# Rounding all four full blocks, and folding a duo by an accumulating DMA

**Profiler page.** How to read it: one execution, slowest core, us unless ns; L and a number is a source line. 1 busy time by engine, 2 the same in 40 slices (tenths; PEclk the granted TensorE clock), 3 DMA queues, 4 the chain that set the end, 5 groups by cost and what they waited for, 6 DMA issues and landing times.

```text
span 1736.8 us, 35120 instructions
## 1 busy us (share of the span) xinstructions
PE 1699.4 (98%) x7037; PEld 1312.2 (76%) x7037; DVE 1553.0 (89%) x4777; ACT 1362.2 (78%) x4710; POOL 1501.6 (86%) x791
## 2 busy tenths in 40 slices
PE   2999999999999999999999999999999999999999
PEld 1777777777777777777777777777777777777774
DVE  3799999999999999999999999999999999999983
ACT  2788788878778778877887878878877877887783
POOL 7798999998989989989999899999999987877774
PEclk9999999999999999999999999999999999999999
DMA  4222122122122122122122122212212212212200
GB/s 102 87 82 65 59 81 72 51 81 81 42 80 82 44 79 81 45 79 81 51 73 81 60 63 81 70 53 81 75 49 81 81 43 76 79 42 75 79 1 1
DMA packets 87282, 115.79 MB, mean 67 GB/s; under 512 B 15752, under 2 KB 37576, under 8 KB 87257
## 3 DMA queue, kind: packets, MB, share of 16 engines
q1 hardware_dynamic: 78242, 110.57, 20.0%
q0 software_dynamic: 8192, 4.21, 1.5%
q10 hardware_dynamic: 823, 0.75, 0.1%
HBM read 107.22 MB, written 8.26 MB: 66 GB/s over the span
## 4 chain that ended last, share of the span: by engine, by line
PE 97%; POOL 2%; issue 0%; ACT 0%; DMA 0%; DVE 0%; ACTq 0%; POOLq 0%
PE inner L884 27%; PE inner L882 27%; PE inner L883 27%; PE maps_sum L809 6%; PE maps_sum L822 2%; PE maps_sum L826 2%; PE maps_sum L823 2%; POOL embedded L376 1%; PE maps_sum L804 1%; PE inner L954 1%; PE inner L863 1%; POOL scaled L390 0%; PE inner L947 0%; PE inner L942 0%; PE maps_sum L793 0%
## 5 line engine op out<-in xcount | busy, mean ns | idle before, releaser
L541 ACT ACTIVATE scaled<-inner,fields 128x128 f32<-128x128 f32 x4096 | 1110.7, 382 | 283.5 <-PE inner L884 260.0
L390 POOL TENSOR_TENSOR scaled<-scaled 128x2048 f32<-128x2048 f32 (+2 forms) x384 | 1149.2, 2993 | 132.2 <-DVE scaled L732 108.5
L732 DVE SCALAR_TENSOR_TENSOR scaled<-inner,fields,scaled 128x128 f32<-128x128 f32 x4096 | 1132.6, 345 | 114.5 <-PE inner L884 82.7
L882 PE MATMUL inner<-filter_high,maps_low 128*128 128x512 f32 x2048 | 839.5, 410 | 1.1 <-DVE maps_low L685 1.0
L884 PE MATMUL inner<-filter_high,maps_high 128*128 128x512 f32 x2048 | 809.4, 395 | 0.0
L883 PE MATMUL inner<-filter_low,maps_high 128*128 128x512 f32 x2048 | 807.2, 394 | 0.0
L882 PEld LDWEIGHTS inner<-filter_high,maps_low 128*128 128x128 f32 x2048 | 385.8, 188 | 114.9 <-issue 24.3
L883 PEld LDWEIGHTS inner<-filter_low,maps_high 128*128 128x128 f32 x2048 | 386.4, 189 | 97.8 <-issue 14.8
L884 PEld LDWEIGHTS inner<-filter_high,maps_high 128*128 128x128 f32 x2048 | 385.3, 188 | 90.5
L376 POOL DMA_INDIRECT embedded<-in_tbl,ids_all x256 | 247.7, 967 | 68.7 <-issue 48.1
L673 DVE TENSOR_TENSOR pairs<-pairs,spread 128x1280 f32<-128x1280 f32 x126 | 186.9, 1483 | 0.0
(11 more groups left out here) (85 smaller groups left out, 511.4 us busy)
## 6 DMA issues: line engine op xcount, KB each, us to landing
pairs<-wrapped_fields SPq DMA_DIRECT2D x313, 256.0 KB, 4.4
repeated<-wrapped_fields SPq DMA_DIRECT2D x63, 256.0 KB, 2.9
wrapped_fields<-early_t SPq DMA_DIRECT2D x126, 64.0 KB
embedded<-in_tbl,ids_all POOLq DMA_INDIRECT x256
top<-in_W_top SPq DMA_DIRECT2D x2, 256.0 KB, 8.2
top<-in_W_top SPq DMA_DIRECT2D x1, 512.0 KB, 6.4
pairs<-wrapped_fields ACTq DMA_DIRECT2D x2, 256.0 KB, 4.7
ids_all<-in_ids SPq DMA_DIRECT2D x1, 112.0 KB, 2.3
```

The source lines that it names most:

```text
L390: nc.gpsimd.tensor_tensor(tiles[:, :, 0:width], tiles[:, :, 0:width], tiles[:, :, width:2 * width], ALU.add).then_inc(folded, 1)
L541: last = nc.scalar.activation(scaled[:, duo, a, at:at + MAPS], s_banks[a][:, c * MAPS:(c + 1) * MAPS], ACT.Copy, scale=fields[:, par, j, i ...
L732: nc.vector.scalar_tensor_tensor(out=acc, in0=v_banks[step % 2 * 2 + a][:, c * MAPS:(c + 1) * MAPS], scalar=fields[:, par, duo * 2 + a, h: ...
L882: nc.tensor.matmul(y[:, :], low, filter1_high[:, cols], start=True, stop=False)
```

**Old kernel.**

| | before |
|---|---|
| median of three runs | 1736.94 us |
| the profiled execution, its own time | 1738.54 us |
| the profiled execution, span in the trace | 1736.8 us |
| TensorE busy | 1699.4 us (98%) |
| VectorE busy | 1553.0 us (89%) |
| GpSimd busy | 1501.6 us (86%) |
| ScalarE busy | 1362.2 us (78%) |
| granted TensorE clock | 0.999 |
| DMA queue q1 (hardware): packets, MB, share of 16 engines | 78242, 110.57 MB, 20.0% |
| DMA queue q0 (software): packets, MB, share of 16 engines | 8192, 4.21 MB, 1.5% |
| chain that ended last, by engine | TensorE 97%, GpSimd 2% |

**Task.**

```python
e = jnp.stack([tbl_f[ids[:, f]] for f in range(32)], axis=1)      # b, 32 fields, 32 wide (d)

def _cin_forward(inputs, filters):
    x0 = inputs
    prev = inputs
    outs = []
    for W in filters:                                              # (1, 32*32, 128), (1, 32*128, 128)
        z = jnp.einsum('bhd,bmd->bhmd', x0, prev)
        b, h, m, d = z.shape
        z = z.reshape(b, h * m, d)
        cur = jnp.einsum('bpd,pn->bnd', z, W[0])
        cur = jax.nn.relu(cur)
        prev = cur
        outs.append(cur)
    return jnp.sum(jnp.concatenate(outs, axis=1), axis=-1)         # b, 256

h = jnp.concatenate([z, dense_ctx], axis=1)
h = jnp.maximum(h @ W_top1 + b_top1, 0.0)
h = jnp.maximum(h @ W_top2 + b_top2, 0.0)
y = h @ W_top3
```

**Modification.** All four full blocks are split into a rounded part and a rest (`ROUNDED = 0`), so ScalarE rounds and VectorE subtracts four blocks instead of two, and the plain fp32 matmuls of groups 1 to 63 are replaced by three fp32r matmuls per block; the rounded parts are contracted after step 4. To make room in SBUF, two tensors of the start now lie in `total`. The fold of a duo is made in another way: the order in which ScalarE fills `scaled` is turned, VectorE's chain goes to column 1024, the upper half of `scaled` except its first 128 columns is added to the lower half by a DMA that accumulates, those 128 columns are added by GpSimd, and the folds of width 512, 256 and 128 are made one duo later. After the first duo of a group GpSimd waits until VectorE has made the rests. ScalarE waits for the transfer and for the folds region by region. The last duo is folded by GpSimd alone. VectorE pools the last group's total during step 7 instead of step 5.

```diff
@@ -44,6 +44,11 @@
 GATHERS, AHEAD = FIELDS // (GROUPS_OF_BT * 2), FIELDS // 2
 
 
+REGIONS = (2, 3, 1, 0)
+UPPER = 1024
+FOLDED_FOR = {0: 1, 2: 2, 3: 4}
+
@@ -54,15 +59,15 @@
 
 PAIRS_AFTER = [0, 2]
 
-ROUNDED = 2
-FULL_AFTER, HIGH_AFTER, RESTS_AFTER, LAST_CONTRACT_AFTER = 4, 5, 5, 6
+ROUNDED = 0
+FULL_AFTER, HIGH_AFTER, RESTS_AFTER, LAST_CONTRACT_AFTER = 4, 4, 5, 6
 REPEAT_AFTER = [0, 2]
 LAST_COPIES, ROUND_AFTER, REST_AFTER = 3, 3, 3
 
 FILTER_REST, PAIR_REST = 1, 2
 HALF = COLS // 2
 EARLY_AFTER, TURN_AFTER, TURNED_AFTER = 0, 1, 2
-FIELDS_AFTER, MAPS_AFTER, SPLIT_AFTER, POOL_MAPS_AFTER, POOL_TOTAL_DURING = 4, 6, 6, 7, 5
+FIELDS_AFTER, MAPS_AFTER, SPLIT_AFTER, POOL_MAPS_AFTER, POOL_TOTAL_DURING = 4, 6, 6, 7, 7
 
...
@@ -142,6 +143,11 @@
 
         scaled = sb("scaled", [P, 2, 2, S_FILLS * COLS])
         total = sb("total", [P, 2, COLS])
+
+
+        no_total = total[:, :, :].rearrange("p a c -> p (a c)")
+        filter0_sum = no_total[:, 0:BLOCKS * MAPS].rearrange("p (t n) -> p t n", t=BLOCKS)
+        twice = no_total[:, BLOCKS * MAPS:BLOCKS * MAPS + TILES * 2 * FIELDS].rearrange("p (j f) -> p j f", j=TILES)
...
@@ -222,6 +228,7 @@
         chain_added = sem("chain_added")
         fill_scaled = sem("fill_scaled")
         folded = sem("folded")
+        transferred = [sem(f"transferred{duo}") for duo in range(DUOS)]
         pooled_folded = sem("pooled_folded")
         total_added = sem("total_added")
         pooled1_added = sem("pooled1_added")
@@ -377,22 +384,35 @@
                                         bass.IndirectOffsetOnAxis(ap=ids_all[:, bt, f:f + 1], axis=0)
                                         ).then_inc(rows_gathered, 16)
 
-            def fold_duo(bt, g, duo):
-
-                G = bt * GROUPS_OF_BT + g
-                before = (G * DUOS + duo) * FOLDS
+            def add_by_transfer(n):
+
+                tiles = scaled[:, n % DUOS, :, :]
+                pool.wait_ge(fill_scaled, (n + 1) * (2 * S_FILLS))
+                pool.dma_start(tiles[:, :, MAPS:UPPER], tiles[:, :, UPPER + MAPS:2 * UPPER],
+                               accum_op=ALU.add).then_inc(transferred[n % DUOS], 16)
+
+            def add_chain(n, width=MAPS):
+
+                tiles = scaled[:, n % DUOS, :, :]
+                pool.wait_ge(fill_scaled, (n + 1) * (2 * S_FILLS))
+                pool.wait_ge(chain_added, (n + 1) * V_ADDS)
+                nc.gpsimd.tensor_tensor(tiles[:, :, 0:width], tiles[:, :, 0:width], tiles[:, :, UPPER:UPPER + width],
+                                        ALU.add).then_inc(folded, 1)
+
+            def fold_levels(n):
+
+                G, duo = n // DUOS, n % DUOS
                 tiles = scaled[:, duo, :, :]
-                pool.wait_ge(fill_scaled, (G * DUOS + duo + 1) * (2 * S_FILLS))
-                pool.wait_ge(chain_added, (G * DUOS + duo + 1) * V_ADDS)
-                for n, width in enumerate((1024, 512, 256)):
-                    if n:
-                        pool.wait_ge(folded, before + n)
+                if n < GROUPS * DUOS - 1:
+                    pool.wait_ge(transferred[duo], (G + 1) * 16)
+                for k, width in enumerate((COLS, 256)):
+                    pool.wait_ge(folded, n * FOLDS + 1 + k)
                     nc.gpsimd.tensor_tensor(tiles[:, :, 0:width], tiles[:, :, 0:width], tiles[:, :, width:2 * width],
                                             ALU.add).then_inc(folded, 1)
-                pool.wait_ge(folded, before + 3)
+                pool.wait_ge(folded, n * FOLDS + 3)
                 if positive(G - 1):
                     pool.wait_ge(total_added, (G - 1) * TILES)
-                here = total[:, g % 2, duo * 2 * MAPS:(duo + 1) * 2 * MAPS].rearrange("p (j n) -> p j n", j=2)
+                here = total[:, G % 2, duo * 2 * MAPS:(duo + 1) * 2 * MAPS].rearrange("p (j n) -> p j n", j=2)
                 nc.gpsimd.tensor_tensor(here, tiles[:, :, 0:MAPS], tiles[:, :, MAPS:2 * MAPS],
                                         ALU.add).then_inc(folded, 1)
 
@@ -412,14 +432,28 @@
                 gather(bt, f)
                 if n == DENSE_WANTED:
                     nc.gpsimd.memset(early_t[0:1, 0:1], 0.0).then_inc(dense_wanted, 1)
-            for n in range(GROUPS * DUOS):
-                fold_duo(n // (GROUPS_OF_BT * DUOS), n // DUOS % GROUPS_OF_BT, n % DUOS)
+            for n in range(GROUPS * DUOS - 1):
+                add_by_transfer(n)
                 first = FIELDS + AHEAD + n * GATHERS
-                for bt, f in rows[first:first + GATHERS]:
-                    gather(bt, f)
-                bt, left = n // (GROUPS_OF_BT * DUOS), -(n + 1) % (GROUPS_OF_BT * DUOS)
-                if left == 1:
-                    fold_pooled(bt)
+                if n % DUOS == 0:
+                    for bt, f in rows[first:first + GATHERS]:
+                        gather(bt, f)
+                    if n < (GROUPS - 1) * DUOS:
+
+                        pool.wait_ge(rests_ready, n // DUOS + 2)
+                if n:
+                    fold_levels(n - 1)
+                if n % (GROUPS_OF_BT * DUOS) == GROUPS_OF_BT * DUOS - 1:
+                    fold_pooled(n // (GROUPS_OF_BT * DUOS))
+                if n % DUOS:
+                    for bt, f in rows[first:first + GATHERS]:
+                        gather(bt, f)
+                add_chain(n)
+            fold_levels(GROUPS * DUOS - 2)
+            fold_pooled(BATCH_TILES - 1)
+
+            add_chain(GROUPS * DUOS - 1, UPPER)
+            fold_levels(GROUPS * DUOS - 1)
 
         @block.scalar
         def _(act):
@@ -526,9 +560,11 @@
             def group(G, par, more1, more2):
                 for step in range(STEPS):
                     duo, i = step // S_FILLS, step % S_FILLS
-                    if i == 0 and positive(G * DUOS + (duo - 1)):
-
-                        act.wait_ge(folded, (G * DUOS + (duo - 1)) * FOLDS)
+                    if i == 0 and positive(G):
+                        act.wait_ge(transferred[duo], G * 16)
+                    if i in FOLDED_FOR and positive(G):
+
+                        act.wait_ge(folded, G * (DUOS * FOLDS) + (FOLDED_FOR[i] + (duo - DUOS) * FOLDS))
                     if more1 and step == FIELDS_AFTER:
                         fields_can_be_taken(G + 1)
                     if more2 and step == EARLY_AFTER:
@@ -537,7 +573,7 @@
                         j = duo * 2 + a
                         act.wait_ge(inner_ready, G * SLOTS + (step * 4 + a + 1))
                         for c in range(UNIT_H):
-                            at = (i * UNIT_H + c) * MAPS
+                            at = (REGIONS[i] * UNIT_H + c) * MAPS
                             last = nc.scalar.activation(scaled[:, duo, a, at:at + MAPS],
                                                         s_banks[a][:, c * MAPS:(c + 1) * MAPS], ACT.Copy,
                                                         scale=fields[:, par, j, i * UNIT_H + c:i * UNIT_H + c + 1])
@@ -728,7 +764,7 @@
 
                             dve.wait_ge(chain_added, G * (DUOS * V_ADDS) + (step * 2 * UNIT_H + n - 1))
                         h = (S_FILLS + i) * UNIT_H + c
-                        acc = scaled[:, duo, a, 0:MAPS]
+                        acc = scaled[:, duo, a, UPPER:UPPER + MAPS]
                         nc.vector.scalar_tensor_tensor(out=acc, in0=v_banks[step % 2 * 2 + a][:, c * MAPS:(c + 1) * MAPS],
                                                        scalar=fields[:, par, duo * 2 + a, h:h + 1], in1=acc,
                                                        op0=ALU.mult, op1=ALU.add).then_inc(chain_added, 1)
```

More of the change, by code:

```diff
@@ L107, in dlrm_tower @@
         identity = sb("identity", [P, P])
-        filter0_sum = sb("filter0_sum", [P, BLOCKS, MAPS])
         filter1_full = sb("filter1_full", [P, FIELDS * MAPS])
@@ L122, in dlrm_tower @@
         early_t = sb("early_t", [P, P])
-        twice = sb("twice", [P, TILES, 2 * FIELDS])
         repeated = sb("repeated", [P, 2, COLS])
```

**Outcome.** Change in run time: +0.73%.

| | before | after |
|---|---|---|
| median | 1736.77 us | 1749.1 us |
| ratio, 95% interval | | 1.0073 (1.0055 to 1.009) |
| span of the profiled execution | 1736.8 us | 1747.2 us |
| TensorE busy | 1699.4 us | 1703.1 us |
| VectorE busy | 1553.0 us | 1609.3 us |

The kernel became slower by 12 us, about 31 us away from the forecast of 1718 us. The groups account for it: TensorE's transpose that turns the fields (once per group) has a median distance of 25.78 us before (912.07 to 937.85 us, for one) and 25.98 us after (916.05 to 942.02). Sixty-two such distances make 12 us.

What follows compares the result with a forecast made beforehand. TensorE, busy for 98% of the span, was taken as the bound. From 1736.77 us, 0.32 us saved in each of 63 groups (20 us), less 1 to 2 us for stalls, gave 1718 us, range 1714 to 1730 us.

Steps and rivals of the forecast that it cites:

- The gain on TensorE: Field products of the next group: two blocks go from 0.86 to 0.70 us each, 0.32 us per group, 20 us over 63 groups.
- ScalarE's rounding: ScalarE rounds 1,024 columns instead of 512 per half: about 0.45 us more twice per group, against 4.1 us of waits.
- VectorE's subtraction: VectorE subtracts 2,560 columns instead of 1,536: 1.1 to 1.2 us more, against waits of 1.7 us per group.
- the tight point: VectorE's waits after the longer subtraction and the 0.32 us by which the group shrinks: some 0.2 us left per group.
- VectorE, if it became the limit: VectorE alone, made the bound by its longer subtraction, would only eat a part of the gain.
- GpSimd was said to be freed: On GpSimd, a fold of 5.4 us per duo gives way to a small addition and one DMA.
- the transfer to be off the path: The accumulating DMA adds 0.92 MB per duo: 3 us, and even at a third of that rate within a duo's 12.9 us.
- The way to the other side that was named: Transfer lasts 14.5 us, ScalarE waits for its buffer: 128 duos 1.6 us longer each, about 1,940 us; slower got 0.13.
- what is added lies off that path if it fits: Added work on ScalarE, VectorE and the transfer fits into waits or a duo, off the path that sets the end.
- 1 to 2 us for stalls of TensorE: Allowance for TensorE stalls, left because VectorE has only some 0.2 us to spare per group: 1 to 2 us.

**Why the prediction was wrong.**

The main cause of the outcome is the pooling of the last group's total, which the change moved in VectorE's queue from step 5 to step 7 of a group. Moved by itself in the kernel before, it raised the time from 1735.87 to 1750.58 us; moved back to step 5 in the changed kernel (by pooling each total one group later) it lowered the time from 1749.1 to 1720.47 us.

How it acts: at step 5 VectorE waits for TensorE anyway, so part of the 1.4 us of additions is free there (in the kernel before, moving them away raised VectorE's waits for TensorE from 1.3 to 2.1 us per group). Step 7 is the last of a group. Behind it come the chain of step 0, the first half of the pairs, steps 1 and 2 and the second half, with no idle time between in which to catch up. The second half of the pairs starts 6.13 us instead of 5.28 us after TensorE's transpose in the group. ScalarE can round it only then, TensorE waits for the rounding and, in the next step, for ScalarE's late scaling. Some 0.5 us per group is lost, against 0.33 us won.

The cost of the move depends on what stands behind the rounding. It was 14.7 us in the kernel before, and 28.6 us (1749.1 - 1720.47) in the changed one, where the rounded blocks follow directly on step 4 and TensorE reaches them before they are rounded. The other parts of the change cost little: with the pooling in step 7 and two blocks rounded, the new fold took 1751.58 us and the old one 1750.58.

Point by point:

- The gain on TensorE, three matmuls per block instead of plain fp32, was put at 0.32 us per group and 20 us in all. Right per group: a group takes 25.78 us before, 25.45 us in the changed kernel if the excess of the distances between starts is taken off, and 25.49 us in the run with the pooling back in step 5. By the medians of the whole kernel that run gained 15.4 us.
- ScalarE's rounding was put at 0.45 us more per half; 1.09 us against 0.66, right. To hold it against ScalarE's 4.1 us of waits per group was not. The rounding does not need time somewhere in the group; it needs it between the end of the pairs and the end of TensorE's step 4. With the rounded blocks' matmuls moved from behind step 4 to behind step 5 the kernel took 1890.39 us, 141 us more, although ScalarE still waited 5.0 us per group for TensorE.
- VectorE's subtraction was put at 1.1 to 1.2 us more per group; 1.06 us measured (2.81 against 1.75). It was called the tight point, with 0.2 us left. It does fit: with the same work in a better order the kernel took 1720.47 us, and VectorE still waited 0.7 us per group for TensorE and ScalarE. The prediction also said that VectorE, if it became the limit, would eat only a part of the gain; its late pairs ate all of it and 12 us more.
- GpSimd was said to be freed and the transfer to be off the path, with 3 us and up to three times that as its length. It lands after 7.4 us, and with the transfer cut to 16 columns the time stayed at 1748.62 us. Right. The way to the other side that was named, a transfer longer than a duo, did not happen.
- The step that failed is "what is added lies off that path if it fits", by sums per group: it charged VectorE with what it does more, not with what it does later. The moved pooling was in the diff, and no term of the sum had it, since it adds no work. "1 to 2 us for stalls of TensorE" stood where the runs show 0.5 us per group, some 31 us in all.

The slow outcome was thus not the price of the idea. The fold made one duo later is what keeps the total from being ready in step 5: in the changed kernel GpSimd writes the second half of the last group's total from 932.41 to 933.14 us, while VectorE's step 5 runs from about 930.5 us. The pooling was put where the data would be ready, and not where the engine had time. That pooling the same total in step 5 would have made VectorE wait is read from the row below; no run tried it.

```profile
932.41 0.73 POOL L416 TENSOR_TENSOR total<-scaled 128x256 f32<-128x256 f32 x1
```

**What to carry to other kernels.**

When a change moves an operation to another place in an engine's order of work, it can have a price even where its work and everybody's sums stay the same: look up which of the engine's later results another engine waits for, and how much idle time lies between the new place and that result. Idle time of an engine counts only if it lies behind the added work and ahead of the next deadline; a sum over a whole group hides that. If a delayed input can no longer be met at the old place, consume it a whole period later at the same place before trying a later place in the same period.

**What the runs showed that was not expected.**

One step of placement was worth far more than any duration in the change: 1720, 1749, 1794 and 1890 us came from kernels with the same work on each engine, apart from the place of 1.4 us on VectorE or of eight matmuls on TensorE. In the slowest of them TensorE waits 1.9 us at one place in each group, and in 17 of 61 groups its granted clock then falls to half (0.52 from 605 to 607 us, the level of 1.2 GHz) for about 3 us; such a group takes 29.4 us instead of 27.8. The granted clock of its span was 0.984, against 1.0 in the others, and some 27 of the 141 us are the clock and not the waits.

GpSimd's indirect DMA issue, about 1 us as a rule, took 3.18 us where it met VectorE's subtraction. The timelines of GpSimd and VectorE in the run with the pooling back in step 5:

```profile
933.61 1.07 POOL L383 DMA_INDIRECT embedded<-in_tbl,ids_all  x1 [0.30 <-issue]
934.98 3.18 POOL L383 DMA_INDIRECT embedded<-in_tbl,ids_all  x1 [0.30 <-issue]
```

```profile
934.49 2.81 DVE L715 TENSOR_TENSOR rests<-pairs,rounded 128x2560 fp32r<-128x2560 f32 x1
```

The issue ends 0.85 us after the subtraction does, as if it had begun only then; the subtraction keeps its 2.81 us. So it was in all 50 groups from 100 to 1400 us of this run in which an issue began after the subtraction had. In the changed kernel, 49 issues began 0.3 to 0.5 us ahead of the subtraction and took 0.98 us, and the subtraction kept its 2.81 us. The Trainium skill, on the page "SBUF — State Buffer", section "SBUF: two separate sides", calls the port pair that VectorE and GpSimd share an exclusive lock, which a VectorE instruction with two SBUF inputs holds for its whole length against a GpSimd instruction that reads SBUF. The first rows agree with that, if the issue counts as such a reader: it takes its row numbers from `ids_all` in SBUF. The 49 others do not: by the same section the pair goes to whichever starts first, a GpSimd instruction too, and the other is blocked, but the subtraction was neither delayed nor lengthened by an issue that had begun before it. Which part of an issue needs the pair is not shown. It cost TensorE nothing here: no group of that run took more than 25.54 us, and GpSimd had 500 us to spare.
